# Stage 3 of the last pair: four zero-padded products into one accumulator per column half, the first half placed inside the second half's stream

### What does this kernel compute?

```python
def _L0_cond_ref(x, condition, weights):          # x: 128 x 64 x 1024 (B, C, T), float32
    W = weights[condition]                        # weights: 16 x 64 x 64 (S, C, D), one picked per batch
    return jnp.einsum('bct,bcd->bdt', x, W)

def _L0_ffn_ref(x, w_q, scale, bias):             # w_q: 1024 x 1024 int8
    w = w_q.astype(jnp.float16) * scale[None, :]
    out = jnp.einsum('bsi,io->bso', x, w)
    return out + bias

x = x + _L0_ffn_ref(_L0_cond_ref(x, itok_B_0_15, L0_cond_weights), L0_ffn_w_q, L0_ffn_scale, L0_ffn_bias)
```

### What does the change do?

The last pair's stage 3 gets its own tables and its own accumulators. `last_cw[b][n]` is a 128x128 table, zero but for the 64 columns of batch `b`, which hold the table's high (n = 0) or low (n = 1) part. GpSimd zeroes the four tables at the start; ScalarE fills them during pair 1, and the last pair's own `pick` is gone. Four products, two per batch, accumulate into one bank `last_ps[h]` of 128x512, so that both batches and both parts are summed there. The first column half's four products stand before k = 5 of the last pair's second stage 2 half, the second half's four after it. VectorE adds each half to `res` in one instruction of 128 rows, and SyncE stores it.

```diff
+    LAST_TURN = 5
+        last_cw = [[sb(f"last_cw{b}_{n}", [P, P], fp32r) for n in range(TWO)] for b in range(BP)]
+        last_ps = [pb(f"last_ps{h}", [P, NH], fp32) for h in range(HALVES)]
...
+                    for h in range(HALVES):
+                        sp.wait_ge(s_last_res, h + 1)
+                        sp.dma_start(out_pairs[LAST, :, cols(h)], res[LAST % SLOTS][:, cols(h)]
+                                     ).then_inc(s_last_out, DMA)
...
+            for b in range(BP):
+                for n in range(TWO):
+                    nc.gpsimd.memset(last_cw[b][n][:, :].bitcast(fp32), 0.0).then_inc(s_zeros, 1)
...
-            rounds(pool, period, 2)
+            rounds(pool, period, 1)
...
+            def pick_last():
+                act.wait_ge(s_zeros, BP * TWO)
+                for b in range(BP):
+                    c = act.value_load(cond_sb[0:1, bass.ds(LAST * BP + b, 1)], min_val=0, max_val=S - 1)
+                    for n in range(TWO):
+                        nc.scalar.activation(last_cw[b][n][:, b * D:(b + 1) * D],
+                                             parts[:, bass.ds(c, 1), n * D:(n + 1) * D].bitcast(fp32)
+                                             .rearrange("p a d -> p (a d)"), ACT.Copy).then_inc(s_last_cw, 1)
...
-                    pick(pair, s % TWO)
-                if isinstance(pair, int) and pair - 1 == LAST:
-                    for b in range(BP):
-                        act.wait_ge(s_last_o, b + 1)
-                        act.wait_ge(s_both, BP * LAST)
-                        nc.scalar.activation(low[rows(b), cols(0)], o_ps[b][rows(1 - b), cols(0)], ACT.Copy
-                                             ).then_inc(s_low, 1)
+                    if isinstance(pair, int) and pair == LAST:
+                        pass
+                    else:
+                        pick(pair, s % TWO)
+                if isinstance(pair, int) and pair == 1:
+                    pick_last()
...
-                    for b in range(BP):
-                        dve.wait_ge(s_last_o, b + 1)
-                        dve.wait_ge(s_low, BP * LAST + b + 1)
-                        nc.vector.tensor_tensor(both[LAST % TWO][rows(b), cols(0)], o_ps[b][rows(b), cols(0)],
-                                                low[rows(b), cols(0)], ALU.add).then_inc(s_both, 1)
                     dve.wait_ge(s_xb, PAIRS)
                     end = res[LAST % SLOTS]
-                    for b in range(BP):
-                        dve.wait_ge(s_last_o, BP + b + 1)
-                        nc.vector.tensor_tensor(end[rows(b), cols(1)], o_ps[b][rows(b), cols(1)],
-                                                end[rows(b), cols(1)], ALU.add).then_inc(s_last_sum, 1)
-                    for b in range(BP):
-                        dve.wait_ge(s_last_sum, b + 1)
-                        nc.vector.tensor_tensor(end[rows(b), cols(1)], o_ps[b][rows(1 - b), cols(1)],
-                                                end[rows(b), cols(1)], ALU.add).then_inc(s_last_res, 1)
+                    for h in range(HALVES):
+                        dve.wait_ge(s_last_o, h + 1)
+                        nc.vector.tensor_tensor(end[:, cols(h)], last_ps[h][:, :], end[:, cols(h)], ALU.add
+                                                ).then_inc(s_last_res, 1)
...
+            def last_stage3(h):
+                for b in range(BP):
+                    if b == 0:
+                        pe.wait_ge(s_last_cw, BP * TWO)
+                    pe.wait_ge(s_ghi, GP * LAST + BP * h + b + 1)
+                    pe.wait_ge(s_glo, GP * LAST + BP * h + b + 1)
+                    for n in range(TWO):
+                        last = nc.tensor.matmul(last_ps[h][:, :], last_cw[b][n][:, :], gg[LAST % TWO][b][:, cols(h)],
+                                                start=(b == 0 and n == 0), stop=(b == BP - 1 and n == TWO - 1))
+                last.then_inc(s_last_o, 1)
...
-                    pe.wait_ge(s_cw, BP * PAIRS)
-                    pe.wait_ge(s_both, BP * LAST)
-                    for h in range(HALVES):
-                        for b in range(BP):
-                            pe.wait_ge(s_ghi, GP * LAST + BP * h + b + 1)
-                            pe.wait_ge(s_glo, GP * LAST + BP * h + b + 1)
-                            stage3_half(LAST % TWO, b, h).then_inc(s_last_o, 1)
+                    last_stage3(1)
                     return
...
-                stage2(s % TWO, 1)
+                for k in range(KT):
+                    if isinstance(pair, int) and pair == LAST and k == LAST_TURN:
+                        last_stage3(0)
+                    product(s % TWO, 1, k)
```

More of the change, by code:

```diff
@@ L139, in cond_ffn_residual @@
         s_tlo = sem("table_low_ready")
+        s_zeros = sem("last_cw_zeroed")
+        s_last_cw = sem("last_cw_ready")
         s_xq = [sem(f"xq_loaded{s}") for s in range(SLOTS)]
@@ L155, in cond_ffn_residual @@
         s_last_o = sem("last_pair_o_done")
-        s_last_sum = sem("last_pair_sum_ready")
         s_last_res = sem("last_pair_half_ready")
@@ L259, in period @@
                     pool.wait_ge(s_both, BP * (pair - 1))
-                    c = cols(0) if isinstance(pair, int) and pair - 2 == LAST else slice(0, O)
-                    nc.gpsimd.tensor_tensor(res[t][:, c], res[t][:, c], both[s % TWO][:, c], ALU.add
+                    nc.gpsimd.tensor_tensor(res[t][:, :], res[t][:, :], both[s % TWO][:, :], ALU.add
                                             ).then_inc(s_res, 1)
@@ L329, in period @@
                         act.wait_ge(s_cond, DMA)
-                    pick(pair, s % TWO)
-                if isinstance(pair, int) and pair - 1 == LAST:
-                    for b in range(BP):
-                        act.wait_ge(s_last_o, b + 1)
-                        act.wait_ge(s_both, BP * LAST)
-                        nc.scalar.activation(low[rows(b), cols(0)], o_ps[b][rows(1 - b), cols(0)], ACT.Copy
-                                             ).then_inc(s_low, 1)
-                elif exists(pair - 1):
+                    if isinstance(pair, int) and pair == LAST:
[4 more added lines that the diff above has]
+                    pick_last()
+                if exists(pair - 1) and not (isinstance(pair, int) and pair - 1 == LAST):
                     for b in range(BP):
@@ L400, in period @@
                 if isinstance(pair, int) and pair - 1 == LAST:
-                    at_least(dve, s_res, pair - 2)
-                    for b in range(BP):
-                        dve.wait_ge(s_last_o, b + 1)
-                        dve.wait_ge(s_low, BP * LAST + b + 1)
-                        nc.vector.tensor_tensor(both[LAST % TWO][rows(b), cols(0)], o_ps[b][rows(b), cols(0)],
-                                                low[rows(b), cols(0)], ALU.add).then_inc(s_both, 1)
                     dve.wait_ge(s_xb, PAIRS)
                     end = res[LAST % SLOTS]
-                    for b in range(BP):
-                        dve.wait_ge(s_last_o, BP + b + 1)
-                        nc.vector.tensor_tensor(end[rows(b), cols(1)], o_ps[b][rows(b), cols(1)],
-                                                end[rows(b), cols(1)], ALU.add).then_inc(s_last_sum, 1)
-                    for b in range(BP):
-                        dve.wait_ge(s_last_sum, b + 1)
-                        nc.vector.tensor_tensor(end[rows(b), cols(1)], o_ps[b][rows(1 - b), cols(1)],
-                                                end[rows(b), cols(1)], ALU.add).then_inc(s_last_res, 1)
+                    for h in range(HALVES):
+                        dve.wait_ge(s_last_o, h + 1)
+                        nc.vector.tensor_tensor(end[:, cols(h)], last_ps[h][:, :], end[:, cols(h)], ALU.add
+                                                ).then_inc(s_last_res, 1)
                 elif exists(pair - 1):
```

### What did one profiled run look like?

How to read it: one execution, slowest core, us unless ns; L and a number is a source line. 1 busy time by engine, 2 the same in 40 slices (tenths; PEclk the granted TensorE clock), 3 DMA queues, 4 the chain that set the end, 5 groups by cost and what they waited for, 6 DMA issues and landing times.

```text
span 579.6 us, 9490 instructions
## 1 busy us (share of the span) xinstructions
PE 551.0 (95%) x2320; PEld 438.6 (76%) x2320; DVE 429.9 (74%) x468; ACT 391.9 (68%) x592; POOL 444.0 (77%) x198
## 2 busy tenths in 40 slices
PE   4569999999999999999999999999999999999994
PEld 1347788888888888888888888888888888888883
DVE  1587777777777777777787777778777877777766
ACT  3546677767676776777676767767776767677664
POOL 1145977888788878878888887888787788778774
PEclk8669999999999999999999999999999999999997
DMA  2524655555565556556655665566556655665522
GB/s 86 152 93 144 203 168 184 201 187 170 198 203 176 182 196 202 172 181 203 201 167 187 205 202 163 191 204 203 166 188 203 203 169 186 203 201 169 196 86 109
DMA packets 53882, 102.86 MB, mean 177 GB/s; under 512 B 3185, under 2 KB 36978, under 8 KB 53874
## 3 DMA queue, kind: packets, MB, share of 16 engines
q1 hardware_dynamic: 53874, 102.77, 54.1%
HBM read 69.21 MB, written 33.55 MB: 177 GB/s over the span
## 4 chain that ended last, share of the span: by engine, by line
PE 91%; SPq 3%; DVE 2%; DMA 2%; issue 1%; ACT 0%; DVEq 0%; ACTq 0%
PE g_ps L431 81%; PE o_ps L458 10%; DMA xq<-in_x_dram 2%; SPq L185 2%; SPq L193 1%; DVE w L374 1%; DVE both L422 0%; DVE res L411 0%; DVE xt L352 0%; DVE gg L358 0%; DVE w L367 0%; DVE both L405 0%; ACT low L341 0%; ACT gg L293 0%; DVEq L91 0%
## 5 line engine op out<-in xcount | busy, mean ns | idle before, releaser
L431 PE MATMUL g_ps<-w,xt_hi 128*128 128x512 f32 x1024 | 408.5, 399 | 19.9 <-POOL xt_lo L252 10.4
L431 PE MATMUL g_ps<-w,xt_lo 128*128 128x512 f32 x1024 | 408.6, 399 | 0.0
L293 ACT ACTIVATE gg<-g_ps 64x512 fp32r<-64x512 f32 x256 | 152.0, 594 | 153.5 <-PE g_ps L431 150.4
L431 PEld LDWEIGHTS g_ps<-w,xt_hi 128*128 128x128 f32 x1024 | 194.1, 190 | 68.7 <-issue 12.7
L431 PEld LDWEIGHTS g_ps<-w,xt_lo 128*128 128x128 f32 x1024 | 194.8, 190 | 47.0
L358 DVE TENSOR_TENSOR gg<-g_ps,gg 64x512 fp32r<-64x512 f32 x256 | 176.4, 689 | 70.0 <-ACT gg L293 63.6
L422 DVE TENSOR_TENSOR both<-o_ps,low 64x1024 f32<-64x1024 f32 x126 | 154.0, 1222 | 53.2 <-ACT low L341 51.3
L262 POOL TENSOR_TENSOR res<-res,both 128x1024 f32<-128x1024 f32 x64 | 153.5, 2398 | 44.0 <-DVE both L422 43.1
L271 POOL TENSOR_TENSOR res<-res,bias_bc 128x1024 f32<-128x1024 f32 x64 | 138.3, 2162 | 55.0 <-DMA res<-in_x_dram 54.9
L240 POOL TENSOR_TENSOR xt_lo<-xt,xt_hi 128x1024 fp32r<-128x1024 f32 x63 | 152.3, 2418 | 18.0 <-ACT xt_hi L280 18.0
L341 ACT ACTIVATE low<-o_ps 64x1024 f32<-64x1024 f32 x126 | 127.6, 1013 | 1.6
(11 more groups left out here) (18 smaller groups left out, 19.6 us busy)
## 6 DMA issues: line engine op xcount, KB each, us to landing
xq<-in_x_dram SPq DMA_DIRECT2D x256, 128.0 KB
res<-in_x_dram SPq DMA_DIRECT2D x64, 512.0 KB, 6.9
out_dram<-res SPq DMA_DIRECT2D x63, 512.0 KB, 7.6
wq_words<-in_L_ffn_w_q_dram SPq DMA_DIRECT2D x8, 128.0 KB
table<-in_L_cond_weights_dram SPq DMA_DIRECT2D x2, 256.0 KB, 6.3
out_dram<-res SPq DMA_DIRECT2D x2, 256.0 KB, 2.0
scale_bc<-in_L_ffn_scale_dram SPq DMA_DIRECT2D x1, 256.0 KB, 3.3
bias_bc<-in_L_ffn_bias_dram SPq DMA_DIRECT2D x1, 256.0 KB, 8.1
```

What stands on the lines that cost most here:

```text
L293: nc.scalar.activation(gg[two][b][rows(b), cols(h)], g_ps[h][rows(b), :], ACT.Copy).then_inc(s_ghi, 1)
L431: last = nc.tensor.matmul(g_ps[h][:, :], part[two][:, k, :], w[:, k, cols(h)], start=(k == 0 and part is xt_hi), stop=(k == KT - 1 and par ...
```

### What were the times without the change?

| | |
|---|---|
| time, median of 3 runs (lowest to highest) | 582.98 us (581.53 to 585.49) |
| span of the profiled execution | 579.6 us |
| TensorE matmuls, busy | 551.0 us, 95% |
| VectorE / ScalarE / GpSimd, busy | 429.9 / 391.9 / 444.0 us |
| chain that ended last, by engine | PE 91%, SP queue 3%, DVE 2%, DMA 2% |
| ScalarE copy `gg<-g_ps`, 64x512 (L293) | mean 594 ns |
| VectorE `gg<-g_ps,gg`, 64x512 (L358) | mean 689 ns |
| store of half a pair, 256 KB, issue to landing | 2.0 us |

### What was predicted before the run?

TensorE was taken to set the pace until the last stream (91% of the chain of waits), then VectorE to end the kernel. The last add moving from 577.09 to 575.0 us gained 2.1 us: 580.9 us predicted, range 578.8 to 583.0.

### Faster or slower?

The edit hardly moved the run time (-0.33%).

The changed kernel takes 580.82 us, the median of 22 runs (578.85 to 581.42), against 582.30 us for the kernel before in as many runs beside it. The medians differ by 1.5 us. The ratio, which is not simply that of the two medians, is 0.9967, with a 95% interval of 0.9956 to 0.9977: 1.9 us less (1.3 to 2.6), within 1%.

The account below looks back on a forecast made before the run.

Parts of the forecast that it names:

- Four products inside the last stream: TensorE's last stream: the first half's four products, at a pitch of 0.24 us, add about 0.95 us without waiting.
- The low parts of the second half: VectorE behind the last stream: low parts start near 572.0 us, 0.65 us later than before, and end near 573.4 us.
- The last product's end: TensorE at the kernel's end: the last product ends near 574.3 us instead of 573.38 us.
- The last add: VectorE at the kernel's end: five of six adds removed, the last ends near 575.0 instead of 577.09 us.
- the assumption with the largest price: VectorE's closing adds: one add taken at 0.7 us for 128 rows as for 64.
- strongest way to slower: Pair 1 and end: filling's 1.9 us passes whole to TensorE, 128-row add takes twice 0.7 us; about 583.6 us.
- off the path: ScalarE near the end: dropping the 0.74 us pick ends the earlier pair's adds about 0.7 us sooner, without shortening the path.
- the store behind it is the same 256 KB: Kernel's end: the store behind the last add stays the same 256 KB as before.
- the place inside the stream: TensorE's last stream: the first half's four products there add about 0.95 us, so the stream ends near 571.35 us.
- The filling of the tables: ScalarE in pair 1: filling adds 4 times 0.31 plus 2 times 0.35, 1.9 us, of which slack should take most.

### Why was the prediction right, and where its reasons were not?

Times "into the last half" count from the first product of the last stage 2 half, so that what happened earlier drops out.

**The time.** 580.9 us was predicted, with 0.94 for within 1%, and 580.82 us measured. The predicted gain was 2.1 us; the measured one is 1.5 us by the medians and 1.9 us by the ratio of 0.9967. That the time was met to 0.1 us is in part luck: the 2.1 us were taken from 582.98 us, the median of three runs of the kernel before, and 22 runs put it at 582.30 us. Main cause: behind the last low parts six VectorE adds of 64 rows at about 0.7 us stood in a row; now two of 128 rows stand there (0.69 us each), the first of which falls into the wait for the last products. The last add ends 8.46 instead of 10.60 us into the last half, 2.14 us sooner. That is not yet the time, since the stores behind it have a limit of their own.

**The terms up to the last add were right.** Four products inside the last stream: 0.95 us predicted, 0.91 us measured. The low parts of the second half: 0.65 us later predicted, 0.61 us measured. The last product's end: 0.9 us later predicted, 0.84 us measured. The last add: 2.1 us sooner predicted, 2.14 us measured. That an add costs 0.7 us for 128 rows as for 64 was the assumption with the largest price; with two 64-row adds per half each took 0.71 us and the last add ended 1.3 us later. (The prediction's strongest way to slower adds up to 583.5 us, not 583.6 us.)

**The step that failed** is the sentence that the `pick` which goes away, ScalarE's 0.74 us of copying the last pair's tables, is "off the path", and with it "the store behind it is the same 256 KB". Without the pick ScalarE copies, VectorE adds and GpSimd finishes the pair before the last sooner, so that its 512 KB store goes out 0.63 us sooner into the last half. In the changed kernel this store sets the end: the last pair's two stores follow it without a gap, 1 MB at about 390 GB/s, and the span ends 4.45 us after its issue. Putting the pick back, with its tables unused, left the last add where it was and moved the end of the span by 0.8 us, from 11.2 to 12.0 us into the last half; the kernel before ends at 13.1 us. So of the 1.9 us from 13.1 to 11.2 us, 1.1 us are there without the pick's removal, and 0.8 us come from it. Without this luck the 2.14 us gained on VectorE would have come out as 1.1 us. The two limits all but meet in the changed kernel: where the last store went out alone, the span ended 2.5 us after the last add, which would be 11.0 us here, and the queue of stores makes it 11.2 us. The Trainium skill states in DMA: Bandwidth & Descriptors, section Issuing engines are not separate DMA queues, that DMAs started by ScalarE, SyncE or GpSimd run on the same 16 DMA engines and interleave; the gapless transfers at the end, all issued by SyncE, agree.

**What the place inside the stream is worth.** The prediction charged 0.95 us for it. With the first half's products behind the stream, in TensorE's wait of 1.49 us for the low part, the last add ended 0.92 us sooner and the time did not fall (ratio to the kernel before 0.9976, interval 0.9959 to 0.9993), as the store still set the end. Once that store was brought forward by 0.77 us as well, the end came 0.7 us sooner, though the last add then ended 0.35 us later.

**The filling of the tables** in pair 1 was put at 1.9 us "of which slack should take most". It takes 1.5 us, and leaving it out changed nothing (ratio 0.9968 without, 0.9967 with it). ScalarE's slack takes all but 0.2 us of it, and that rest is hidden too: ahead of pair 3 TensorE waits 0.9 us for a low part that GpSimd makes late, because the load of x for pair 1 lands late; without the filling this wait was 1.8 us, and pair 3 began no sooner. Filling four times cost 5.7 us more by the medians, of which about 1.9 us were a lower TensorE clock behind a wait of 5.27 us.

**Why the two profiles differ by only 0.8 us.** From the first product of pair 3 to the last half it is 508.11 us before and 508.12 us after, but that product starts at 58.38 us before and at 59.50 us after, as GpSimd got its load 1.14 us later in that run. 13.1 less 11.2 us at the end, less 1.1 us at the start, is the 0.8 us. In runs of the changed kernel and of those variants that leave the load in its place GpSimd began on it at 51.3 to 52.8 us, in the kernel before at 51.41 us. The change puts nothing ahead of this load in its queue, and moving the load forward gained 1.0 us (578.88 against 579.85 us). Why it lands now sooner, now later was not tried, and one profile of the kernel before can't show that the change has no part in it; but 1.9 us at the end and 1.5 to 1.9 us in the times leave, as an estimate, at most some 0.4 us for that.

### What carries over to other kernels?

When a chain of arithmetic at the end is shortened, look at once at what else ends there: list the issues of the last stores and whether the DMA engines rest between them. The chain of waits runs back from the last instruction and did not name the store of the pair before, which set the end of the changed kernel. And compare the stretch in question from a mark of its own: in the two single profiles here the last half started 1.1 us apart, from a load at the start at which the change was not aimed.

### What did the runs show of the hardware?

- Stores that follow each other without a gap: from the issue of the first to the end of the span 4.44 to 4.54 us for 1 MB in ten profiles (about 0.75 us before bytes move, 2.7 us of transfer, 1.0 us behind). A 256 KB store that ends alone: the span ends 2.5 to 2.6 us after the add before it. The Trainium skill, in DMA: Bandwidth & Descriptors, section Anatomy of one DMA, gives for one DMA that GpSimd issues a fixed cost of about 2.0 us and a variable one at 436 GB/s; by it, as an estimate, 1 MB in one DMA would take 4.4 us. The sum agrees within 0.1 us; its parts do not, with 1.75 us fixed and about 390 GB/s here, for three stores that SyncE issues.
- TensorE's clock behind a wait is not the same each time. The windows view (from:to, us in it, the busy times of TensorE's matmuls and weight loads, VectorE, ScalarE and GpSimd with their counts, then granted clock, DMA share and GB/s) of the kernel with two adds per half, whose wait ahead of pair 3 was 1.92 us, then of the one without filling, with a wait of 1.78 us:

```profile
57.70:59.70 2.00, 0.08 (x2) 0.05 (x1) 1.83 (x3) 1.85 (x3) 1.88 (x1) 1.00 0.26 97
59.70:65.20 5.50, 5.50 (x17) 4.38 (x18) 1.38 (x2) 0.39 (x1) 5.04 (x3) 0.69 0.78 233
```

```profile
57.80:59.70 1.90, 0.12 (x2) 0.08 (x1) 1.84 (x3) 1.74 (x3) 1.75 (x1) 1.00 0.27 92
59.70:63.60 3.90, 3.90 (x17) 3.17 (x18) 1.75 (x2) 0.50 (x1) 3.71 (x2) 1.00 0.86 250
```

The next 16 products took 5.51 us in the one, where the clock was for a part at its lower level of 1.2 GHz, and 3.97 us in the other, at 2.4 GHz. That 1.5 us is carried to the end: the last half starts 509.68 us after the first product of pair 3 in the one, and 508.13 us in the other. Two waits that differ by 0.14 us thus differ by 1.7 us in what they cost. Why the clock fell behind the one and not behind the other stays open.
